# A graph-attention layer on one core: byte-wide edge masks turned in pairs

## The diff under test

The mask is one byte an element instead of two. Two neighbouring bytes are transposed as one f16 word, so a slab takes 8 transposes of 128 x 128 instead of 16, and ScalarE's copy reads the turned bytes and writes f16. For pairs to be neighbours, a partition now holds four consecutive nodes instead of nodes 128 apart; rows of `x`, `adj` and the output are addressed accordingly. The two chunks of a unit lie interleaved in `edge`, `pos` and `neg`, so VectorE's compare and TensorE's weight loads go in steps of two elements. The transposes of a slab, before issued eight at a time ahead of a unit's products, are issued singly after every second product block.

```diff
-        mask = [sb(f"mask{k}", [P, RB, SC * P], F16) for k in range(2)]
+        mask = [sb(f"mask{k}", [P, SLAB], I8) for k in range(2)]
+        mask_pairs = [mask[k][:, :].bitcast(F16).rearrange("p (r w) -> p r w", r=RB) for k in range(2)]
...
-        psT = [ps(f"psT{k}", [P, SLAB], F16) for k in range(2)]
+        psT = [ps(f"psT{k}", [P, SLAB // 2], F32) for k in range(2)]
+        turned_pairs = [psT[k][:, 0:SLAB // 4].bitcast(F16) for k in range(2)]
+        turned_edges = [psT[k][:, 0:SLAB // 4].bitcast(I8) for k in range(2)]
...
-        adj_rows = adj.rearrange("(r p) m -> p r m", p=P)
+        adj_rows = adj.rearrange("(g p r) m -> p g r m", p=P, r=RB)
...
-                nc.scalar.activation(mask[k % 2][:, :, :], slab[k][:, :, :], ACT.Tanh,
+                nc.scalar.activation(mask[k % 2][:, :].rearrange("p (r m) -> p r m", r=RB), slab[k], ACT.Tanh,
...
-                nc.scalar.copy(edge[k % EB], psT[k % 2][:, :]).then_inc(edge_ready, 1)
+                nc.scalar.copy(edge[k % EB], turned_edges[k % 2]).then_inc(edge_ready, 1)
...
-                        pos[u][:, at], s_row[:, bass.ds(g[0] * GROUP, GROUP)], neg_t[:, bass.ds(c0 + c, 1)],
-                        e[:, at], ALU.is_le, ALU.is_lt).then_inc(pos_ready, 1)
+                        pos[u][:, c:UW:UC], s_row[:, bass.ds(g[0] * GROUP, GROUP)], neg_t[:, bass.ds(c0 + c, 1)],
+                        e[:, c:UW:UC], ALU.is_le, ALU.is_lt).then_inc(pos_ready, 1)
...
-            def transposes(n, k, half, first):
-
-                if half == 0:
+            def turn_mask(n, k, wb, r, first):
+
+                if wb == 0 and r == 0:
                     pe.wait_ge(mask_ready, n + 1)
                     if not first:
                         pe.wait_ge(edge_ready, n - 1)
-                for c in range(half * UC, half * UC + UC):
-                    for r in range(RB):
-                        at = (c * RB + r) * P
-                        ins = nc.tensor.transpose(psT[k][:, at:at + P], mask[k][:, r, c * P:(c + 1) * P], ident_h[:, :])
-                if half == SU - 1:
+                at = (wb * RB + r) * P
+                ins = nc.tensor.transpose(turned_pairs[k][:, at:at + P], mask_pairs[k][:, r, wb:2 * P:2], ident_h[:, :])
+                if wb == SU - 1 and r == RB - 1:
                     ins.then_inc(psT_ready, 1)
...
-                    at = (c * RB + r) * P
-                    mask_of, values_of = (pos[u][:, at:at + P], neg[u][:, at:at + P]), V[:, bass.ds(c0 + c, 1)]
-
-                    mm(acc[r][:, 0:2 * C1], mask_of[0], values_of[:, :, 0:2, :], start=start, stop=False,
+                    at = slice(r * PAIR + c, (r + 1) * PAIR, UC)
+                    values_of = V[:, bass.ds(c0 + c, 1)]
+
+                    mm(acc[r][:, 0:2 * C1], pos[u][:, at], values_of[:, :, 0:2, :], start=start, stop=False,
                        skip_group_check=True)
+                    if turns is not None and i % 2 == 1:
+                        turn_mask(*turns, i // 2, False)
                     for k in (2, 3):
-                        ins = mm(acc[r][:, 2 * C1:3 * C1], mask_of[1], values_of[:, :, k, :], start=False,
+                        ins = mm(acc[r][:, 2 * C1:3 * C1], neg[u][:, at], values_of[:, :, k, :], start=False,
                                  stop=stop and k == 3, skip_group_check=True)
...
-                        if not (begins and k == 0):
-                            transposes(g * SLABS + b * 2 + k, k, i, False)
-                        elif i == 0:
-
-                            for j in range(SU):
-                                transposes(g * SLABS + b * 2, 0, j, False)
                         u = k * SU + i
                         products(g * UNITS + b * UB + u - UB, b * (UC * UB) - UC * UB + UC * u, u,
-                                 begins and u == 0, False, taken)
+                                 begins and u == 0, False, taken, (g * SLABS + b * 2 + k, k, i))
```

More of the change, by code:

```diff
@@ L9 @@
 F16 = mybir.dt.float16
+I8 = mybir.dt.int8
 I32 = mybir.dt.int32
@@ L56, in gat_kernel @@
     SLAB = SC * GROUP
+    PAIR = 2 * P
     with ExitStack() as ctx:
@@ L146, in gat_kernel @@
         rstd = sb("rstd", [P, RB], F32)
-        psT = [ps(f"psT{k}", [P, SLAB], F16) for k in range(2)]
+        psT = [ps(f"psT{k}", [P, SLAB // 2], F32) for k in range(2)]
+        turned_pairs = [psT[k][:, 0:SLAB // 4].bitcast(F16) for k in range(2)]
+        turned_edges = [psT[k][:, 0:SLAB // 4].bitcast(I8) for k in range(2)]
         acc = [ps(f"acc{r}", [P, 512], F32) for r in range(RB)]
-        p_xt = [psT[k][:, 0:2 * GROUP].bitcast(F32) for k in range(2)]
-        p_srow = [psT[k][:, 2 * GROUP:4 * GROUP].bitcast(F32) for k in range(2)]
+        p_xt = [psT[k][:, 0:GROUP] for k in range(2)]
+        p_srow = [psT[k][:, GROUP:2 * GROUP] for k in range(2)]
         p_wh = [[acc[2 * k][:, 0:2 * CW], acc[2 * k + 1][:, 0:2 * CW]] for k in range(2)]
@@ L215, in gat_kernel, with group_of @@
         pool_step = sem("pool_step")
-        adj_rows = adj.rearrange("(r p) m -> p r m", p=P)
-        x_rows = x.rearrange("(r p) d -> p r d", p=P)
-        out_rows = out.rearrange("(r p) d -> p r d", p=P)
+        adj_rows = adj.rearrange("(g p r) m -> p g r m", p=P, r=RB)
+        x_rows = x.rearrange("(g p r) d -> p g r d", p=P, r=RB)
+        out_rows = out.rearrange("(g p r) d -> p g r d", p=P, r=RB)
+        def group_of(m, g):
+            return m[:, bass.ds(g, 1), :, :].rearrange("p g r d -> p (g r) d")
         def path_of(eng):
@@ L232, in load_x @@
                     sp.wait_ge(xt_ready, b * XR + k - XR + 1)
-                sp.dma_start(x_nat[k], x_rows[:, bass.ds((b * XR + k) * RB, RB), :]).then_inc(x_landed[k], 16)
+                sp.dma_start(x_nat[k], group_of(x_rows, b * XR + k)).then_inc(x_landed[k], 16)
             for k in range(XR):
@@ L243, in load_slab @@
                     sp.wait_ge(mask_ready, g * SLABS + m - RING + 1)
-                sp.dma_start(slab[k][:, :, :],
-                             adj_rows[:, bass.ds(g * RB, RB), bass.ds(m * (SC * P), SC * P)]
+                sp.dma_start(slab[k], group_of(adj_rows, g)[:, :, bass.ds(m * (SC * P), SC * P)]
                              ).then_inc(slab_landed[k], 16)
@@ L261, in _ @@
                 sp.wait_ge(mask_ready, RING)
[L262 to L265, removed]
+                sp.dma_start(adj_row, adj_rows[:, 0, 0, :]).then_inc(row_landed, 16)
+                for r in range(1, RB):
+                    sp.wait_ge(scores_ready, r)
+                    sp.dma_start(adj_row, adj_rows[:, 0, r, :]).then_inc(row_landed, 16)
+                with sp.Fori(1, NG) as g:
+                    for r in range(RB):
+                        sp.wait_ge(scores_ready, g * RB + r)
+                        sp.dma_start(adj_row, adj_rows[:, bass.ds(g, 1), r, :]).then_inc(row_landed, 16)
             sp.wait_ge(out_stored, 16 * (NG + 1))
@@ L469, in store @@
                 act.wait_ge(y_ready, g + 1)
-                act.dma_start(out_rows[:, bass.ds(g * RB, RB), :], y_out[:, :, :]).then_inc(out_stored, 16)
+                act.dma_start(group_of(out_rows, g), y_out[:, :, :]).then_inc(out_stored, 16)
             def load_res(g):
@@ L474, in load_res @@
                     act.wait_ge(res_ready, g)
-                act.dma_start(x_res[:, :, :], x_rows[:, bass.ds(g * RB, RB), :]).then_inc(x_res_landed, 16)
+                act.dma_start(x_res[:, :, :], group_of(x_rows, g)).then_inc(x_res_landed, 16)
             def group(g, first):
@@ L509, in last_group @@
                     act.wait_ge(y_ready, g + r + 2)
-                    act.dma_start(out_rows[:, g * RB + r:g * RB + r + 2, :], y_out[:, r:r + 2, :]).then_inc(out_stored, 16)
+                    act.dma_start(out_rows[:, g, r:r + 2, :], y_out[:, r:r + 2, :]).then_inc(out_stored, 16)
             with act.If(path_of(act) == 1):
@@ L648, in split @@
                 for c in range(UC):
-                    at = slice(c * GROUP, (c + 1) * GROUP)
                     nc.vector.scalar_tensor_tensor(
-                        pos[u][:, at], s_row[:, bass.ds(g[0] * GROUP, GROUP)], neg_t[:, bass.ds(c0 + c, 1)],
-                        e[:, at], ALU.is_le, ALU.is_lt).then_inc(pos_ready, 1)
+                        pos[u][:, c:UW:UC], s_row[:, bass.ds(g[0] * GROUP, GROUP)], neg_t[:, bass.ds(c0 + c, 1)],
+                        e[:, c:UW:UC], ALU.is_le, ALU.is_lt).then_inc(pos_ready, 1)
                 dve.wait_ge(pos_ready, UC * n + UC)
@@ L797, in _ @@
                 general_turns(0, True, lambda q: nc.vector.tensor_scalar(
-                    t_row[:, bass.ds(q * GROUP, GROUP)], p_xt[0], -1.0, None, ALU.mult))
+                    t_row[:, bass.ds(q * GROUP, GROUP)].rearrange("p (i k) -> p k i", k=RB),
+                    p_xt[0].rearrange("p (k i) -> p k i", k=RB), -1.0, None, ALU.mult))
                 dve.wait_ge(turn_copied, NC // RB)
@@ L880, in transposes, with products @@
                         pe.wait_ge(edge_ready, n - 1)
```

(34 more changed lines are left out.)

## What the kernel has to compute

```python
Wh = x @ W                                        # 8192 x 128
e = (Wh @ a1)[:, None] + (Wh @ a2)[None, :]       # a sum of a row score and a column score
e = jnp.where(e > 0, e, 0.2 * e)
e = jnp.where(adj > 0, e, -9e15)
h = elu(softmax(e, axis=1) @ Wh)
x = layernorm(x + h)
```

## Where the time went without the edit

| | before |
|---|---|
| time, median of three runs (lowest to highest) | 1347.2 us (1345.03 to 1348.69) |
| span of the profiled execution | 1344.1 us |
| TensorE matmul busy | 1235.9 us (92%) |
| VectorE busy | 1261.3 us (94%) |
| ScalarE busy | 1062.1 us (79%) |
| GpSimd busy | 253.1 us (19%) |
| transposes of the mask, L884 | 4096, 308.7 us |
| copy out of the turned mask, L429 | 256, 1867 ns each |
| edge mask, L413 | 256, 2013 ns each |
| `pos`, L650 | 1024, 815 ns each |
| `neg`, L654 | 512, 741 ns each |

### Profiler output for the unedited kernel

One profiled execution on the slowest core, in us unless ns is written; L12 is line 12 of the kernel. 1 busy time (PEld: TensorE's weight loads), 2 busy tenths in 40 slices (PEclk: granted clock), 3 DMA queues, 4 the chain that ended last, 5 costly groups with the idle time before them and its releaser, 6 DMA issues.

```text
span 1344.1 us, 45269 instructions
## 1 busy us (share of the span) xinstructions
PE 1235.9 (92%) x16771; PEld 1164.8 (87%) x16771; DVE 1261.3 (94%) x1912; ACT 1062.1 (79%) x774; POOL 253.1 (19%) x204
## 2 busy tenths in 40 slices
PE   8539999999999999999999999999999999999995
PEld 8539989888998988889898988989898899989884
DVE  4799999999999999999999999999999999999997
ACT  6468878878887787888788788878878887878873
POOL 0660021121202121120212112021211211121120
PEclk9859999999999999999999999999999999999997
DMA  6337777778677777768787777877777786777750
GB/s 175 109 101 224 237 217 221 220 222 241 202 233 218 226 226 217 236 209 230 208 235 214 227 225 218 236 214 228 220 229 225 208 247 200 235 218 221 224 162 17
DMA packets 160962, 281.33 MB, mean 209 GB/s; under 512 B 5168, under 2 KB 29872, under 8 KB 160944
## 3 DMA queue, kind: packets, MB, share of 16 engines
q1 hardware_dynamic: 143616, 272.65, 68.7%
q10 hardware_dynamic: 17328, 8.46, 2.1%
HBM read 276.89 MB, written 4.19 MB: 209 GB/s over the span
## 4 chain that ended last, share of the span: by engine, by line
DVE 38%; PE 37%; issue 16%; DVEq 4%; POOL 2%; ACT 2%; ACTq 1%; DMA 0%; POOLq 0%
DVE shared L650 31%; PE acc L904 15%; PE acc L901 14%; PE psT L884 6%; DVE shared L654 4%; POOL scratch L295 2%; DVEq L650 1%; PE acc L830 1%; DVE bn L678 1%; DVEq L653 1%; ACT rest_part L458 1%; DVE scratch L664 1%; DVEq L646 1%; DVEq L700 1%; PE psT L818 1%
## 5 line engine op out<-in xcount | busy, mean ns | idle before, releaser
L901 PE MATMUL acc<-values,shared 128*128 (+1 forms) x4096 | 964.9, 273 | 50.7 <-DVE shared L654 50.7
L904 PE MATMUL acc<-values,shared 128*128 (+1 forms) x8192 | 971.0, 222 | 0.0
L904 PEld LDWEIGHTS acc<-values,shared 128*128 128x128 f16 x8192 | 798.6, 98 | 60.3 <-issue 3.2
L650 DVE SCALAR_TENSOR_TENSOR shared<-s_row,neg_t,x_edge 128x512 f16<-128x512 f16 (+1 forms) x1024 | 793.0, 815 | 20.7 <-ACT x_edge L429 10.3
L429 ACT COPY x_edge<-psT 128x2048 f16<-128x2048 f16 x256 | 477.9, 1867 | 222.3 <-PE psT L884 179.7
L413 ACT ACTIVATE mask<-slabs,edge_bias 128x2048 f16<-128x2048 int32 x256 | 515.3, 2013 | 0.0
L901 PEld LDWEIGHTS acc<-values,shared 128*128 128x128 f16 x4096 | 402.6, 98 | 60.5 <-issue 60.5
L654 DVE TENSOR_TENSOR shared<-shared,x_edge 128x1024 f16<-128x1024 f16 x512 | 379.6, 741 | 17.5
L884 PE MATMUL psT<-ident_h,mask 128*128 128x128 f16 x4096 | 308.7, 220 | 36.1 <-ACT mask L413 36.1
L884 PEld LDWEIGHTS psT<-ident_h,mask 128*128 128x128 f16 x4096 | 252.1, 98 | 36.7 <-ACT mask L413 26.4
L327 POOL TENSOR_TENSOR scratch<-mean_wh,empty 128x512 f32<-128x512 f32 x15 | 15.6, 1039 | 577.3 <-DVE rden L673 577.3
(11 more groups left out here) (84 smaller groups left out, 335.8 us busy)
## 6 DMA issues: line engine op xcount, KB each, us to landing
slabs<-in_adj_dram SPq DMA_DIRECT2D x256, 1024.0 KB, 5.3
x_edge<-in_x_dram SPq DMA_DIRECT2D x16, 256.0 KB, 2.9
scratch<-in_x_dram ACTq DMA_DIRECT2D x16, 256.0 KB, 3.4
out_dram<-scratch ACTq DMA_DIRECT2D x15, 256.0 KB, 5.1
out_dram<-scratch ACTq DMA_DIRECT2D x2, 128.0 KB, 1.9
w_in<-in_L_gnn_W_dram ACTq DMA_DIRECT2D x1, 64.0 KB, 3.2
a_in<-in_L_gnn_a_dram ACTq DMA_DIRECT2D x1, 1.0 KB, 4.3
```

What stands on the lines that cost most here:

```text
L650: nc.vector.scalar_tensor_tensor(pos[u][:, at], s_row[:, bass.ds(g[0] * GROUP, GROUP)], neg_t[:, bass.ds(c0 + c, 1)], e[:, at], ALU.is_le, ...
L901: mm(acc[r][:, 0:2 * C1], mask_of[0], values_of[:, :, 0:2, :], start=start, stop=False, skip_group_check=True)
L904: ins = mm(acc[r][:, 2 * C1:3 * C1], mask_of[1], values_of[:, :, k, :], start=False, stop=stop and k == 3, skip_group_check=True)
```

## A guess before measuring

VectorE was taken to bound the main part, busy 386 of 400 us. Per group, 1 to 2 us plus 1 us less about 1 us gave about 1 us; 16 times that is 16 us, so 1362 us, range 1318 to 1395.

## On the chip

Slower: a run takes 4.6% more time than it did.

The changed kernel takes 1408.2 us (median of four runs, 1407.7 to 1409.3) against 1347.4 us beside it: a ratio of 1.0456, 95% interval 1.0441 to 1.0471. That is 61 us slower, where 15 us were forecast.

A forecast was written before the change was run, and what follows sets the result against it.

The forecast's parts named there:

- VectorE sets the pace, and lighter TensorE can win back only VectorE's idle time: Main part: VectorE is busy 386 of 400 us, so at most its idle time, some 40 us in all, can be gained.
- The transposes between the products lengthen a loop over two slabs, and that makes the kernel slower: Quiet slabs: the loop over two slabs takes 8.8 us, 4.4 us a slab against 4.2 to 4.3 before.
- this chain: From VectorE's hand-over of slab n-2 through products, transposes and copy to splitting slab n: 4.7 us, against VectorE's 4.1.
- What it costs a group: Per group of 16 slabs: a net loss of about 1 us, 16 us over 16 groups.
- waits in quiet slabs: Some nine quiet slabs a group: the longer loop costs 1 to 2 us; slabs that GpSimd slows hide it.
- 1 us at the end of a group: Group's end: ScalarE's evacuation starts behind one more copy of 1.86 us, of which 1 us is charged.
- old waits that vanish: Per group: waits on TensorE disappear, a gain of about 1 us.
- VectorE's compare costs the same with a step of two elements: VectorE's instructions: taken to cost the same after the change; slower strided writes would push the time towards 1400 us.
- Weight loads with a step of two cost the same: TensorE's products: strided weight loads taken to cost the same; slower ones would push the time towards 1400 us.

## Looking back

### Why the prediction was right about the direction and wrong about the size

The forecast was 1362 us, slower by 15; it measured 1408.2, slower by 61.

- **VectorE sets the pace, and lighter TensorE can win back only VectorE's idle time: right.** With the transposes put back ahead of the products and the two chunks of a unit kept apart, so that nothing is read or written in steps, the rest of the change took 1325.9 us, a gain of 20.7 us on the 1346.6 us measured beside it, inside the limit of some 40 us that was read from VectorE's gaps.
- **The transposes between the products lengthen a loop over two slabs, and that makes the kernel slower: right, and the main cause.** With the transposes alone put back ahead of the products the changed kernel took 1355.6 us instead of 1408.2, so their placement is 52.6 us of it. The reverse trial agrees: the old kernel with nothing changed but this placement took 1464.1 us, in one execution. A transpose queued behind a product waits for that product's operands, which VectorE makes; so it cannot finish until VectorE is half a slab further, and ScalarE's copy of 1.87 us then ends after VectorE has run out of work. The forecast had 4.7 us for this chain; the trace shows 4.76.
- **What it costs a group: mis-sized, and this is the step that failed.** The forecast was that a group loses about 1 us: 1 to 2 us of waits in quiet slabs and 1 us at the end of a group, less 1 us of old waits that vanish, with nothing for VectorE's own work. A group lasts 81.8 us instead of 77.6 (distance between the same instruction in two groups), so it loses 4.2 us. VectorE's idle time in a group rose by 2.9 us, where the sum had 1, and its busy time by 1.3 us, where the sum had nothing (means of 14 groups).
  - The quiet slabs waited 2.1 us in the traced group (0.46, 0.30, 0.25, 0.49, 0.46 and 0.17 us), slightly above the upper end.
  - The group's end took another 2.1 us of VectorE's waiting (0.85 at the evacuation, 1.27 two units later), twice the 1 us charged. The waits that the profile names in the kernel before, 1.1 us a group, went, as forecast.
  - What was not foreseen is the 1.27 us: TensorE stood idle for 2.95 us, its granted clock then fell to 0.50 for some 3.3 us, and the next slab's transposes, now strung between products at half speed, came late. With the transposes put back ahead, eight of them ran before TensorE's wait at that place, which was then 2.26 us; the clock stayed at 1.00 and VectorE waited 0.4 us. No run separates the slow clock from the late place in the queue.
  - Readings behind that sum were off by little: the idle time before is 2.7 us a group by the row (14 of 400 us), not 2.6, and no row shows the 4.2 to 4.3 us that it took for a quiet slab before; VectorE's row gives 4.1. The terms also add up to 1 to 2 us, of which the lower end was taken.
- **VectorE's compare costs the same with a step of two elements: wrong.** This was taken as given, at no cost. In quiet stretches it rose from 747 to 791 ns, a pair from 1.41 to 1.47 us, and VectorE's whole busy time by 21.6 us. Undoing the step alone in the changed kernel gave only 9 us, because VectorE's busy time fell by 28.6 us but it then waited 19.8 us more; with the transposes ahead of the products it was worth 29.7 us (1355.6 to 1325.9). This second cost is why the changed kernel with its transposes ahead was still 0.6% slower than the old one.
- **Weight loads with a step of two cost the same: borne out.** A product block of three matmuls keeps about 0.23 us with the step (transposes ahead) and without it.

Undone one after the other, the placement is 52.6 us, then the step 29.7 us, and what is left (byte masks, half as many transposes, four nodes a partition) gains 20.7 us. These differences come to the whole of some 61 us by their making, so the sum checks nothing. In the other order the step is 9.1 us and the placement 73.2 us: the two costs partly hide each other, and the main cause is the placement in either order.

How the 52.6 us split between quiet slabs and group ends can be read from the traces alone, since putting the transposes back undid both at once: of VectorE's waits 2.0 us a group went in the quiet slabs and 1.7 us at the end (means of 14 groups), while a group became 3.3 us shorter. It was not tried whether the stepped read of the edges or the stepped write of the mask slows the compare.

### What to carry to other kernels

In this kernel TensorE's work was ready only as early as what stood ahead of it in the queue: transposes for a later tile that stood ahead of a blocked product filled the wait, while the same transposes strung between the products inherited it, and ScalarE's copy and VectorE's compare behind them started later. Before moving such work, add up the loop from hand-over to hand-over and compare it with what the pacing engine has left to do; here 4.76 against 4.23 us made VectorE wait in quiet stretches, although TensorE's busy time fell. Add up the end of a group in the same way: it cost as much again. Undo bundled edits in combinations as well as singly, since a cost behind a wait (9 us alone) can show its full size (30 us) only once the wait is gone.

### What the runs showed of the hardware

- A compare on VectorE with f32 and f16 inputs of 128 x 512 slowed by 6% of its recorded duration (747 to 791 ns) when its f16 input and its f16 output went in steps of two elements. The Trainium skill, "SBUF — State Buffer", in the note on cachelines under "Door 1: The DMA port swizzle", lets a stride of up to 8 bf16 elements, which are as wide as f16, go for free; the measurement decides, and here a step of two was not free.
- A 128 x 128 f16 transpose of masks costs TensorE about 0.05 us in the stream: 0.45 us for eight in a row, and 0.04 to 0.05 us singly between products (a block of 0.28 us instead of 0.23 to 0.24). The Trainium skill, "TensorE: Matmul & The Clock Gate", Part 1, gives 55.6 ns from start to start for back-to-back matmuls of 128 columns at full clock, which agrees with the eight in a row.
- After 2.95 us idle TensorE's granted clock fell to 0.50, but only about half a microsecond after work had begun again (0.95 for 493 to 494, 0.50 from 494). With the transposes ahead of the products TensorE also stood idle, about 2.3 us, at the group's end that was looked at, and kept a clock of 1.00 there; its clock fell to 0.50 in the middle of a group instead, after 2.48 us idle. Over the whole run its mean clock was as low as that of the slower kernel, 0.962 against 0.963: a low clock cost time only where VectorE came to wait on what TensorE did next.
- ScalarE copies 2048 int8 elements out of PSUM in 1865 ns and 2048 f16 elements in 1867 ns, and it took 1865 ns as well when the bytes were read with a step of two: neither the type nor the step changed it.
